# A row-statistics pass of a post-LN transformer layer computed on the evacuated tile instead of on a reloaded one

## The diff under test

The loop over the reloaded tiles is gone. Its six operations on a tile are a helper `c3a_tile`, called by `c2_evac` right after the store of the tile, and they read `c_xpp` itself. The weight loads, with nothing between them now, are issued after the loads of the first two tiles of stage D; the preparation of tile 1 is issued ahead of the quantization of tile 0.

```
@@ c2_evac
             dma(scr_x1[t * 128:(t + 1) * 128, :], xpp[:], reads=[rxpp],
                 writes=[r_sx1[t]], tag=f"c2s{t}")
+            c3a_tile(t, xpp, rxpp)
+
+    def c3a_tile(t, xbuf, rxbuf):
+        dy, rdy = s_dummy[t % 2]
+        p.step("scalar",
+               lambda e, xb=xbuf, dy=dy: e.activation(dy[:], xb[:],
+                                                      AF.Square),
+               reads=[rxbuf], writes=[rdy], tag=f"c3sq{t}")
+        p.step("vector",
+               lambda e, dy=dy, t=t: e.tensor_reduce(
+                   s_c3sq[:, t:t + 1], dy[:], AX.X, ALU.add),
+               reads=[rdy], writes=[r_c3sq], tag=f"c3qr{t}")
+        p.step("vector",
+               lambda e, xb=xbuf, t=t: e.tensor_reduce(
+                   s_c3sum[:, t:t + 1], xb[:], AX.X, ALU.add),
+               reads=[rxbuf], writes=[r_c3sum], tag=f"c3sr{t}")
+        p.step("vector",
+               lambda e, t=t: e.tensor_scalar(
+                   s_mu3[:, t:t + 1], s_c3sum[:, t:t + 1], 1.0 / DM, None,
+                   ALU.mult),
+               reads=[r_c3sum], writes=[r_mu3], tag=f"c3mu{t}",
+               sync_out=True)
+        p.step("vector",
+               lambda e, xb=xbuf, dy=dy, t=t: e.tensor_scalar(
+                   dy[:], xb[:], s_mu3[:, t:t + 1], None, ALU.subtract),
+               reads=[rxbuf, r_mu3, rdy], writes=[rdy], tag=f"c3d{t}")
+        p.step("vector",
+               lambda e, dy=dy, t=t: e.tensor_reduce(
+                   s_axm[:, t:t + 1], dy[:], AX.X, ALU.max,
+                   apply_absolute_value=True),
+               reads=[rdy], writes=[r_axm], tag=f"c3am{t}")
@@ start of stage D
-    for t in range(NT):
-        xbuf, rxbuf = s_x2t[t % 2]
-        dy, rdy = s_dummy[t % 2]
-        dma(xbuf[:], scr_x1[t * 128:(t + 1) * 128, :], reads=[r_sx1[t]],
-            writes=[rxbuf], tag=f"c3x{t}")
...
-        if t < 8:
-            ldw_chunk(t)
@@ after the 128x16 operations
     d2_pre(0)
+    d2_pre(1)
+    for c in range(8):
+        ldw_chunk(c)
     d2_stage1a(0)
     d2_stage1b(0)
-    d2_pre(1)
     d2_stage1a(1)
     d2_stage1b(1)
```

## What the kernel has to compute

```
x = L0_attn_x                       # (8, 2048, 1024) float32
x = layernorm(x + attn_block(x))    # attn_block: LN, qkv, RoPE, causal softmax, Wo,
                                    #   residual, LN, gelu(h @ W1 + b1) @ W2 + b2, residual
x = layernorm(x + bitffn(x))        # layernorm here: (x - m) / sqrt(v + 1e-5)

def _act_quant(x):
    scale = 127.0 / clip(max(abs(x), axis=-1), 1e-05)
    return clip(round(x * scale), -128, 127) / scale
def bitffn(x):                      # weights rounded to -1, 0, 1 times a scale
    gate = silu(_act_quant(x) @ w_gate.T)
    up = _act_quant(x) @ w_up.T
    return _act_quant(gate * up) @ w_down.T
```

## Where the time went without the edit

| | |
|---|---|
| time, median of 3 | 4054.84 us (4049.38 to 4056.35) |
| profiled execution: time, span | 4049.14 us, 4047.6 us |
| PE busy | 2539.9 us (63%) |
| DVE busy | 1649.6 us (41%) |
| ACT busy | 1025.0 us (25%) |
| spans of the 8 cores | 4022.9 to 4047.6 us |
| granted TensorE clock of the cores | 0.768 to 0.776 |
| HBM read, written | 310.70 MB, 75.50 MB |

### Profiler output for the unedited kernel

The page is one execution under the profiler, slowest core; times in us unless marked ns, Lnnn a source line. Parts: engine busy times, 40 slices in busy tenths (PEclk is TensorE's granted clock), DMA queues, the critical chain, the costliest instruction groups (busy, mean ns, idle before and its releaser), DMA issues.

```text
span 4047.6 us, 36889 instructions; the slowest of 8 cores (4022.9 to 4047.6 us)
## 1 busy us (share of the span) xinstructions
PE 2539.9 (63%) x11368; PEld 1128.1 (28%) x11368; DVE 1649.6 (41%) x2774; ACT 1025.0 (25%) x1450; POOL 208.6 (5%) x235
## 2 busy tenths in 40 slices
PE   2444444556889889704545465878337877854787
PEld 0111111211222222202323233555213333322443
DVE  4554554323332221314555554011365555541433
ACT  2332332322335355210010101232123323320000
POOL 0000000000000000001111111000001001000000
PEclk9666666767889899856666666988668988976888
DMA  6445445330101010094444443011531111114321
GB/s 167 152 143 150 144 152 139 125 89 0 42 12 31 1 42 1 26 176 130 128 123 125 125 125 115 32 35 50 173 128 60 48 60 57 38 51 155 103 88 53
DMA packets 113214, 363.44 MB, mean 90 GB/s; under 512 B 13352, under 2 KB 13673, under 8 KB 109950
## 3 DMA queue, kind: packets, MB, share of 16 engines
q1 hardware_dynamic: 81662, 260.40, 21.4%
q0 software_dynamic: 31360, 100.68, 8.9%
HBM read 310.70 MB, written 75.50 MB: 95 GB/s over the span
## 4 chain that ended last, share of the span: by engine, by line
PE 44%; DVE 18%; DMA 16%; issue 10%; ACT 8%; another core or an unknown queue 1%; DVEq 1%; SPq 1%; ACTq 0%; POOLq 0%
PE p_d L1565 6%; PE p_o L849 6%; PE p_rs L861 5%; PE p_mlp L1121 4%; PE p_u L1386 4%; ACT a_xnt L519 4%; PE p_g L1376 4%; PE p_h L1100 4%; DMA scr_wgt<-c_wtx 3%; DMA scr_wut<-c_wtx 3%; DMA scr_xq<-d_xq 3%; PE p_m L530 3%; PE p_tr L513 2%; PE p_st L799 2%; DMA scr_wdt<-c_wtx 2%
## 5 line engine op out<-in xcount | busy, mean ns | idle before, releaser
L1376 PE MATMUL p_g<-d_wgtb,d_xqt 128*128 128x512 bf16 x1024 | 409.0, 399 | 88.9 <-ACT d_sg L1396 88.9
L1386 PE MATMUL p_u<-d_wutb,d_xqt 128*128 128x512 bf16 x1024 | 407.0, 397 | 23.3 <-DVE d_h L1401 23.3
L1121 PE MATMUL p_mlp<-c_w2b,c_h1c 128*128 128x512 bf16 x1024 | 337.1, 461 | 80.7 <-DMA c_w2b<-w 42.6
L1100 PE MATMUL p_h<-c_xn2t,c_w1b 128*128 128x256 bf16 x2048 | 330.8, 315 | 59.8 <-DMA c_w1b<-w 54.9
L1110 ACT ACTIVATE c_h1c<-p_h,c_b1c 128x256 bf16<-128x256 f32 x256 | 122.0, 476 | 850.6 <-PE p_h L1100 850.6
L513 PE MATMUL p_tr<-c_ident,a_xn 128*128 128x128 bf16 x384 | 97.4, 254 | 333.8 <-ACT a_xnt L519 237.3
L1100 PEld LDWEIGHTS p_h<-c_xn2t,c_w1b 128*128 128x128 bf16 x2048 | 232.8, 114 | 189.7 <-issue 109.9
L530 PE MATMUL p_m<-a_wph,a_xnt 128*128 128x512 bf16 x768 | 275.2, 536 | 1.6 <-DMA a_wph<-wqkv 1.6
L519 ACT ACTIVATE a_xnt<-p_tr,c_gb 128x128 bf16<-128x128 bf16 x384 | 176.8, 460 | 334.0 <-PE p_tr L513 334.0
L1032 PE MATMUL p_trc<-c_ident,c_wqbf 128*128 128x128 bf16 x768 | 83.1, 274 | 277.3 <-DVE c_wqbf L1027 268.3
L815 ACT ACTIVATE b_pta<-p_st,g_bneg 128x1536 bf16<-128x1536 f32 (+1 forms) x120 | 168.0, 1400 | 283.0 <-PE p_st L799 283.0
(11 more groups left out here) (179 smaller groups left out, 3347.6 us busy)
## 6 DMA issues: line engine op xcount, KB each, us to landing
g_xt<-x SPq DMA_DIRECT2D x88, 512.0 KB, 6.5
a_cost<-cosF SPq DMA_DIRECT2D x32, 512.0 KB, 3.9
a_sint<-sinnF SPq DMA_DIRECT2D x32, 512.0 KB, 4.6
a_wst<-wg SPq DMA_DIRECT2D x32, 512.0 KB, 5.7
a_wst<-wu SPq DMA_DIRECT2D x32, 512.0 KB, 5.7
a_wst<-wd SPq DMA_DIRECT2D x32, 512.0 KB, 5.2
c_wst<-wg SPq DMA_DIRECT2D x32, 512.0 KB, 3.8
c_wst<-wu SPq DMA_DIRECT2D x32, 512.0 KB, 3.8
```

Of the source, the lines that this page charges most:

```text
L1100: return lambda e: e.matmul(ph[:, 0:256], s_w1b[:, dinc * INNER + ic * 128: dinc * INNER + (ic + 1) * 128], xnt2[:, dinc * 256:(dinc + 1) ...
L1121: return lambda e: e.matmul(pm[:, h2 * 512:(h2 + 1) * 512], h1c[:, qs * 128:(qs + 1) * 128], s_w2b[:, ic * DM + h2 * 512: ic * DM + (h2 + ...
L1376: return lambda e: e.matmul(pg[:], xqt[:, dinc * 128:(dinc + 1) * 128], s_wgtb[:, dinc * INNER + oc * 512: dinc * INNER + (oc + 1) * 512], ...
L1386: return lambda e: e.matmul(pu[:], xqt[:, dinc * 128:(dinc + 1) * 128], s_wutb[:, dinc * INNER + oc * 512: dinc * INNER + (oc + 1) * 512], ...
```

## Timing with the edit

Change in run time: -0.43%.

The changed kernel takes 4036.52 us (median of 10 runs) against 4051.88 us before. The ratio is 0.9957, 95% interval [0.9945, 0.9969], which is some 17 us. In some executions the four cores of one die show a lower granted clock and take longer; the ratios leave out executions where this is more than slight, and of the run with tiles 0 and 1 loaded whole only cores 0 to 3 are read for its stretches, because its profile shows it on the other die. The forecast was 34 us, with the direction and the range right.

The account below looks back on a forecast made before the run. The prediction took PE's standstill between stages C and D, 120 us, as the time to win: 68 us saved there less 34 us paid in stage C gives 34 us gained, 4020 us, with 3996 to 4044 in 8 of 10 cases.

Parts of the forecast that it names:

- the gap: Between stages C and D: PE's standstill from the first weight load's issue to the first gate matmul, forecast about 68 us shorter.
- the price: In stage C: time lost to the added statistics, 17 us over five groups plus 17 us in two evacuations, 34 us.
- The gap is 16 tiles of statistics, and what is left is the weight load: Between stages C and D: statistics make PE wait 120 us; without them 16.8 MB at 343 GB/s remains, landing some 54 us.
- The gap shrinks by about 68 us: Between stages C and D: PE runs freely about 57 us after the old load start, before at about 126 us.
- 126 us before and 57 after: Start of stage D: when PE is past needing all weight chunks, counted from the old start of the loads.
- 3 us later than before, for the last statistics: Before stage D's weight load: 3 us allowed because the fence now waits for the last tile's statistics.
- Each of five late groups pays 3.4 us, because PE waits for the second tile's first add and a gelu stands behind the square: Stage C: about 2.4 us for the delayed add and 1 us for the gelu in each group, 17 us in all.
- In the two early evacuations all of 8.5 us counts, since VectorE paces PE: Stage C, two evacuations among the weight blocks: VectorE itself paces PE, so all of 8.5 us counts, 17 us more.
- late half: Stage C, five groups: 3.4 us each for the delayed add and gelu, 17 us.
- early half: Stage C, the two evacuations among the weight blocks: 8.5 us each, 17 us.
- The way to a slower kernel, with a weight load at 230 GB/s: Stage C loses some 9 us per group and weights load at only 230 GB/s: about 4066 us; chance of slower 0.06.

## Review

### Why the prediction was half right

The main cause of the measured gain is that PE's idle time between the MLP stage and the gate and up matmuls shrank by 56 us (mean over the cores of the stretch from the last MLP matmul to the first quantization of gate times up, 169.3 to 113.1), because 16 reloads and their statistics no longer stand there. The MLP stage gave 35 us of it back (1074.9 to 1109.7). With 5 us of small growth elsewhere, 16 to 17 us are left, which is the gain measured. The forecast of 34 us was off by 11.8 us in the gap, by 0.8 in the price, and by the 5.1 us elsewhere, which it had left at nothing.

- "The gap is 16 tiles of statistics, and what is left is the weight load": right. The load ran at 346 to 351 GB/s, and PE saw the last chunk 55.1 us after the first weight load was issued; the prediction said 54.
- "The gap shrinks by about 68 us": the step that failed. It was 56.2. The prediction's own terms, 126 us before and 57 after, give 69, so 12.8 us are to be explained; 8.2 of them are the start of the weight loads. The prediction let them start 3 us later than before, for the last statistics. They started 11.2 us later, counted from the last MLP matmul (16.4 to 27.6). 3.9 us of that is what the 3 us were meant for: the last tile comes 2.3 us later behind the statistics of the tile before it, and the first tile load now waits for the last tile's subtraction instead of for its store. The other 7.3 us is the queue: the change puts the loads of tiles 0 and 1 ahead of the weights, each tile is loaded in two halves that both write the same tracked buffer, so the second half waits until the first has landed, and the queue stands still in that time. The prediction had these loads in its sum only by their bytes. With these two tiles loaded whole the weights came 1.4 us after the first tile load instead of 8.2, and the gap was 6 us shorter (cores 0 to 3). The Trainium skill, "DMA: Bandwidth & Descriptors", section "Anatomy of one DMA — SWDGE (gpsimd) path", says that DMA engines do not wait on semaphores, and that any such wait is held by the issuing sequencer before dispatch. The trace agrees: the weight loads behind the second halves were held with them, and the first eleven were issued 0.4 to 1.1 us apart once the halves were through.
- The other 4.6 us lie behind the first weight load. Counted from its issue, PE had done its first group of 16 matmuls at 124.8 us in the kernel before (mean over the cores), where the prediction took 126: 1.2 us. In the changed kernel the same point came at 55.6, not 54: 1.6 us, of which 1.1 is the landing. From there to the first quantization it took 29.9 us instead of 28.1, and the clock accounts for nearly all of that. In the kernel before, the first eight of the back-to-back gate and up matmuls ran at a granted clock of about 0.5 (1.2 GHz), inside the first group, and the ones after them at 1.00 (2.4 GHz). In the changed kernel the first group runs one matmul at a time between landings, the clock stays at 0.50 for all of these 41 us, and the second group pays: 8 matmuls 0.43 us apart instead of 0.22, which is 1.7 us.
- "Each of five late groups pays 3.4 us, because PE waits for the second tile's first add and a gelu stands behind the square": right in both parts, with 2.3 us for the add (2.4 forecast) and 1.5 for the gelu (1 forecast) in the trace of one group, and 20.6 us instead of 17 in the stretch. Without the statistics the late stretch took 367.5 us, as before the change. With the second tile's adds moved ahead of the first tile's statistics, and a buffer of its own for each tile's sum, it took 361.9. The Trainium skill, "Perfetto Trace Analysis", section "Tensor Engine Instruction (MATMUL, LD_WEIGHTS)", calls the queue of ScalarE a strict FIFO. The trace agrees: a gelu whose matmuls were done at about 2754.2 in the changed kernel started only as the square ended, at 2767.6.
- "In the two early evacuations all of 8.5 us counts, since VectorE paces PE": nearly right. Each took 8.3 us more on every core, but the stretch grew by 14.2 us, not 17; where the other 2.4 us went was not followed. With the adds moved ahead each took 2.5 us less (19.8 to 17.3) and the stretch 1.9 us less.
- That the price came out at 34.8 us for 34 forecast is in part luck: its late half was 3.6 us too small and its early half 2.8 us too large.
- The way to a slower kernel, with a weight load at 230 GB/s, did not come. Taking out 8 MB of reloads did not change the rate by much (343 GB/s before, 346 to 351 after).

What stays open: the growth of 1 to 2 us in each of the stages that the change does not touch is smaller than the spread of the cores in them (4 to 19 us), and was not followed. The gain from loading two tiles whole is known by its stretches; the interval of its ratio is too wide to give the size. No run has both repairs, whole loads of tiles 0 and 1 and the adds ahead of the statistics, so whether their gains add is not shown.

### What to carry to other kernels

When a pass over reloaded data is folded into the producer, price the fold by the order on the engines: what stands between two operations that TensorE waits for counts, less the wait that it takes the place of, even if the engine is mostly idle. Here 6 us of statistics stood in place of a wait of 3.6 us for a store, and TensorE paid 2.3 us. Put the work that nobody waits for behind the work that somebody waits for; with the adds of both tiles first, and a buffer for each tile's sum, the kernel with the same operations took 3991.74 us instead of 4036.52. And when a large load is moved behind small ones on one queue, look at the waits of the small ones: each stops the queue for all that follow.

### What the runs showed of the hardware that was not expected

- Issuing a transfer of 1 MB took the queue 0.3 to 0.8 us for the first ten weight loads, and 2.5 to 4.4 us for each of the last six (changed kernel, core 4), about as long as 1 MB takes at 350 GB/s (3.0 us); with tiles 0 and 1 loaded whole one took 6.6 us. The first silu of tile 0 stands on ScalarE behind the quantization of tile 2, whose load is issued behind the weights; it ran at 2990.8, 8 us after its matmuls, and PE, which had three buffers for these sums, did not wait (core 4):
```profile
2988.39 1.15 ACT L1333 ACTIVATE d_q<-d_x2t,g_dsx 128x1024 f32<-128x1024 f32 x1 [43.70 <-DVE d_x2t L1320]
2989.55 1.28 ACT L1393 ACT_TABLE_LOAD   x1
2990.84 0.69 ACT L1393 ACTIVATE d_sg<-p_g,g_dcg 128x512 f32<-128x512 f32 x1
2992.56 0.69 ACT L1393 ACTIVATE d_sg<-p_g,g_dcg 128x512 f32<-128x512 f32 x1 [1.03 <-DVE d_h L1398]
```
- The wait of PE for the gelu was 1.5 us when the wait for the add was 9.3, and 2.8 when that was 3.4: the second wait had been hidden in part under the first, and it took a run to show how much.
